# A transformer layer over sixteen sequences: the twelve middle steps written out instead of looped three times

### Which function is being tuned?

```python
q, k, v = X @ Wq.T + bq, X @ Wk.T + bk, X @ Wv.T + bv
scores = where(j > i, -inf, q @ k.T / sqrt(E))
x = layernorm(X + softmax(scores, axis=-2) @ v)      # softmax over the queries i
# experts: 8 routed (2 chosen, in one of two groups of four, by sigmoid scores and bias), and one shared
h = relu(x @ up.T) ** 2
out = layernorm(x + routed_and_weighted(h) @ down + shared(h) @ shared_down)
```

### Which lines change?

The sequence number of every step becomes a constant of the program. The loops over turns go away on all five streams (SyncE, GpSimd, ScalarE, VectorE, TensorE), and twelve steps stand one behind the other. The work of a step, its order on every engine and its buffers stay.

```diff
-        def seq(turn, n):
-
-            return Seq(turn * 4 + n, n % 4, n % 2, turn * 2 + n // 2)
-
-        s = [seq(0, n) for n in range(SEQ)]
+        s = [Seq(k, k % 4, k % 2, k // 2) for k in range(SEQ)]
...
-            for k in range(4):
+            for k in range(SEQ + 3):
                 if k >= 3:
                     store(s[k - 3])
-                load(s[k + 2])
-            with sp.Fori(1, SEQ // 4 - 1) as turn:
-                for n in range(4):
-                    store(seq(turn, n - 3))
-                    load(seq(turn, n + 2))
-            for k in range(SEQ - 4, SEQ + 3):
-                store(s[k - 3])
                 if k + 2 < SEQ:
                     load(s[k + 2])
...
-            with dve.Fori(1, SEQ // 4) as turn:
-                for n in range(4):
-                    step(seq(turn, n), seq(turn, n - 1), seq(turn, n - 2), seq(turn, n - 3))
+            for k in range(4, SEQ):
+                step(s[k], s[k - 1], s[k - 2], s[k - 3])
```

More of the change, by code:

```diff
@@ L351, in _ @@
             y_rstd(s[3])
-            with pool.Fori(1, SEQ // 4) as turn:
-                for n in range(4):
-                    step(seq(turn, n), seq(turn, n - 1), seq(turn, n - 2), seq(turn, n - 3))
+            for k in range(4, SEQ):
+                step(s[k], s[k - 1], s[k - 2], s[k - 3])
             routing_weight(s[SEQ - 2])
@@ L503, in _ @@
             exponentials(s[3], 3)
-            with act.Fori(1, SEQ // 4) as turn:
-                for n in range(4):
-                    step(seq(turn, n), seq(turn, n - 1), seq(turn, n - 2), seq(turn, n - 3))
+            for k in range(4, SEQ):
+                step(s[k], s[k - 1], s[k - 2], s[k - 3])
             square(s[SEQ - 3], 3)
@@ L1150, in _ @@
             up_block(s[1], 5)
-            with pe.Fori(1, SEQ // 4) as turn:
-                for n in range(4):
-                    step(seq(turn, n), seq(turn, n - 1), seq(turn, n - 2), seq(turn, n - 3))
+            for k in range(4, SEQ):
+                step(s[k], s[k - 1], s[k - 2], s[k - 3])
             attend(s[SEQ - 1])
```

### Where does the old version spend its time?

How to read it: one execution, slowest core, us unless ns; L and a number is a source line. 1 busy time by engine, 2 the same in 40 slices (tenths; PEclk the granted TensorE clock), 3 DMA queues, 4 the chain that set the end, 5 groups by cost and what they waited for, 6 DMA issues and landing times.

```text
span 302.7 us, 7409 instructions
## 1 busy us (share of the span) xinstructions
PE 286.5 (95%) x2108; PEld 225.6 (75%) x2108; DVE 250.5 (83%) x945; ACT 160.9 (53%) x374; POOL 86.2 (28%) x191
## 2 busy tenths in 40 slices
PE   6988999999999999998999999998999999999990
PEld 6664778877778777876787777876877878786780
DVE  0479988798989798868989899869998989898964
ACT  2145656566563756637365655635665563736740
POOL 2002313242314233221333322133332214234211
PEclk9999999999999999999999999999999999999997
DMA  4412111030302103030120303030030301001011
GB/s 119 160 38 69 39 34 35 3 105 2 105 3 58 50 0 106 1 106 0 38 67 0 105 0 104 1 82 24 1 105 0 105 0 35 1 1 37 1 53 53
DMA packets 20670, 13.96 MB, mean 46 GB/s; under 512 B 1440, under 2 KB 18336, under 8 KB 20640
## 3 DMA queue, kind: packets, MB, share of 16 engines
q1 hardware_dynamic: 20064, 13.32, 15.2%
q10 hardware_dynamic: 576, 0.33, 0.4%
HBM read 9.45 MB, written 4.19 MB: 45 GB/s over the span
## 4 chain that ended last, share of the span: by engine, by line
PE 74%; DVE 9%; issue 7%; ACT 4%; POOL 2%; DMA 1%; POOLq 0%; DVEq 0%; SPq 0%
PE bank_y L1058 21%; PE bank_h L1050 17%; PE bank_o L1006 11%; PE bank_s L993 9%; PE bank_a L971 4%; DVE g_sb L648 3%; PE bank_b L1033 2%; ACT rootT L426 2%; PE bank_a L985 2%; PE bank_b L985 2%; DVE stats L694 2%; PE bank_b L1024 1%; ACT probsT L394 1%; PE bank_o L945 1%; DMA wk_sb<-Wk 1%
## 5 line engine op out<-in xcount | busy, mean ns | idle before, releaser
L1058 PE MATMUL bank_y<-down_sb,r 128*128 128x128 f32 x768 | 102.9, 279 | 0.1
L1058 PEld LDWEIGHTS bank_y<-down_sb,r 128*128 128x128 f32 x768 | 94.0, 192 | 11.7 <-issue 7.0
L437 ACT ACTIVATE r<-g_sb 128x512 f32<-128x512 f32 x96 | 59.9, 627 | 32.0 <-PE bank_y L1058 20.7
L1050 PE MATMUL bank_h<-x1T,up_parts 128*128 128x512 f16 x276 | 74.5, 379 | 1.7
L648 DVE SCALAR_TENSOR_TENSOR g_sb<-bank_h,rootT 128x512 f32<-128x512 f32 x60 | 39.5, 677 | 10.5 <-ACT rootT L426 10.2
L993 PE MATMUL bank_s<-xT,wT 128*128 128x512 f32 (+3 forms) x120 | 43.2, 445 | 1.8 <-ACT probsT L394 1.8
L1006 PEld LDWEIGHTS bank_o<-vn,probsT 128*128 128x128 f32 x320 | 38.0, 192 | 5.9 <-issue 5.7
L1050 PEld LDWEIGHTS bank_h<-x1T,up_parts 128*128 128x128 f16 x276 | 25.8, 98 | 18.6 <-DVE g_sb L648 4.7
L394 ACT ACTIVATE probsT<-bank_s,shift 128x512 f32<-128x512 f32 (+3 forms) x60 | 31.8, 534 | 13.8 <-DVE shift L671 13.6
L326 POOL TENSOR_TENSOR vn<-v_sb,prob_inv 128x512 f32<-128x512 f32 x15 | 15.6, 1040 | 80.1 <-DVE prob_inv L676 80.1
L1006 PE MATMUL bank_o<-vn,probsT 128*128 128x128 f32 x320 | 38.4, 275 | 0.0
(11 more groups left out here) (113 smaller groups left out, 376.5 us busy)
## 6 DMA issues: line engine op xcount, KB each, us to landing
x_sb<-X SPq DMA_DIRECT2D x16, 256.0 KB, 3.2
out<-z_out SPq DMA_DIRECT2D x16, 256.0 KB, 2.4
xT<-XT SPq DMA_DIRECT2D x15, 256.0 KB, 2.8
up_sb<-up SPq DMA_DIRECT2D x1, 384.0 KB, 4.0
down_sb<-down SPq DMA_DIRECT2D x1, 384.0 KB, 5.4
xT<-XT ACTq DMA_DIRECT2D x1, 256.0 KB, 3.4
wq_sb<-Wq SPq DMA_DIRECT2D x1, 64.0 KB, 3.0
wk_sb<-Wk SPq DMA_DIRECT2D x1, 64.0 KB, 3.2
```

Of the source, the lines that this page charges most:

```text
L437: act.activation(r2[b % 3][:], g_sb[b % 2][:], ACT.Square).then_inc(r2_set, 1)
L1050: last = pe.matmul(up_bank(q, b)[:], up_parts[:, w, b], x1T[q.par][:, x], start=(n == 0), stop=(n == 2))
L1058: last = pe.matmul(bank_y[:, t * E:(t + 1) * E], r2[b % 3][:, t * P:(t + 1) * P], down_sb[:, b], start=(b == 0 and t == 0), stop=(b == NB ...
```

### How fast was the old version?

| what | before |
| --- | --- |
| median of 3 runs | 304.6 us (303.53 to 304.75) |
| profiled execution: its time, its span | 304.65 us, 302.7 us |
| instructions in the profile | 7409 |
| busy: PE, VectorE (DVE), ScalarE (ACT), GpSimd (POOL) | 95%, 83%, 53%, 28% of the span |
| mean granted TensorE clock | 0.993 of full speed |
| instruction queues: packets, MB | 9, 0.15 and 21, 0.17 |

### Did it help?

The edit saved 0.83% of the run time.

| what | before | after |
| --- | --- | --- |
| median, 6 runs each | 304.59 us (303.53 to 304.78) | 301.82 us (301.17 to 302.75) |
| profiled execution: its time, its span | 304.65 us, 302.7 us | 301.17 us, 299.2 us |
| instructions in the profile | 7409 | 6600 |
| busy: PE, DVE, ACT, POOL | 95%, 83%, 53%, 28% | 95%, 84%, 53%, 29% |
| instruction queues: packets, MB | 9, 0.15 and 21, 0.17 | 17, 0.28 and 17, 0.14 |

The ratio of the times is 0.9917, with a 95% interval from 0.9893 to 0.9940: the change makes the kernel faster by 2.8 us.

What follows compares the result with a forecast made beforehand. The prediction took TensorE to bound the twelve steps; removing 1.40 + 1.27 = 2.67 us behind the jumps gave 304.6 - 2.7 = 301.9 us. It expected 302.0 us, between 300.9 and 303.6 us.

Steps and rivals of the forecast that it cites:

- TensorE bounds the steps, so register work is hidden: Ordinary step inside a turn: PE busy 17.21 of 17.35 us, so removing register work can win at most 0.14 us per step.
- Two steps lose 1.40 and 1.27 us because VectorE stands still behind the jump: First two steps of a later turn: 18.75 and 18.62 us instead of 17.35 us; straight code removes 2.67 us.
- Nothing else on the path moves, so a straight step is like the ordinary one: All twelve steps: matmuls, order and buffers stay, so each straight step should match turn one's first step, 17.34 us.
- Instruction supply could make straight code slower, at 1.3 us in every step: Rival, twelve straight steps: VectorE waits for instructions in each, giving 317.5 us; slower by over 0.5% had chance 0.08.
- the sum's 301.9 us: Whole kernel: 304.6 us before, less 2.7 us from the steps behind jumps, gives 301.9 us.

### Why was the prediction right?

The main cause of the 2.8 us is VectorE's wait for its own instructions behind the two jumps of its loop (2.99 and 2.87 us from jump to target). VectorE as straight code alone, with all other loops kept, took 301.89 us where the kernel before took 304.36 us; with VectorE's loop alone put back, the changed kernel took 304.84 us. The other engines' loops and all the register counts cost nothing that shows in the time.

The prediction went by these points:

- **TensorE bounds the steps, so register work is hidden.** Right. PE is busy for 17.21 us of a step before and after. 809 instructions fewer stand in the profile (6600 against 7409), and no step got shorter that did not begin a turn.
- **Two steps lose 1.40 and 1.27 us because VectorE stands still behind the jump.** Right in place and size. By the starts of the steps the loss was 1.41 and 1.29 us, and both steps are now as long as the others. The way of the delay was right too: statistics, shifts, exponentials, then PE's wait for a score bank, 0.86 us before and gone after.
- **Nothing else on the path moves, so a straight step is like the ordinary one.** This is the step that was a little off: a step takes 17.38 us as straight code and took 17.35 us inside a turn. Over the eleven steps between the first and the last start that is some 0.3 us, so 2.37 us came back rather than 2.67 us. VectorE causes it: the kernel with straight code on VectorE alone has 17.38 us, and the one with short turns on VectorE, straight code on the others, 17.35 us. It stands in the chain of waits between PE's transposes and the next up block. This is the chain of the kernel with straight code on VectorE alone, from 137.9 to 140.5 us (start, us, what):

```profile
138.29 0.59 ACT rootT L426
138.89 0.03 issue
138.91 0.05 DVEq L176
138.97 0.04 issue
139.01 0.70 DVE g_sb L648
```

and this is that of the kernel with short turns, from 139 to 142 us:

```profile
139.15 0.59 ACT rootT L418
139.74 0.03 issue
139.77 0.02 DVEq L176
139.79 0.04 issue
139.84 0.70 DVE g_sb L639
```

  VectorE's queue takes 0.05 us before the gated product, not 0.02 us: a wait instruction, 0.05 us long in all twelve steps with straight code and 0.02 us in all twelve with short turns. PE waits for that product, and stands idle for 0.17 and 0.14 us ahead of the up block behind it, in each of the twelve steps. Why the wait instruction takes longer in straight code is left open.
- **Instruction supply could make straight code slower, at 1.3 us in every step.** It didn't: no step exceeds 17.38 us. The prediction took the wait behind the jump for one on instructions, and that held: instruction supply is what the loop paid for. It did not say that the length of a turn decides. A turn of VectorE holds 417 instructions; with turns of two steps, 212 instructions, VectorE jumped five times instead of twice and the kernel took 301.63 us, as little as straight code.

Beside these measurements: the Trainium skill's page "Runtime: NRT & Kernel Launch", section "Instruction fetch mechanics", says that instructions are fetched ahead in order only, and that a taken branch whose target lies outside the pages at hand must wait for a DMA fetch. The trace agrees: a fetch of 8192 bytes starts 1.05 us after VectorE's jump, and the next instruction comes 2.99 us after it. The same section gives most engines room for 512 instructions and TensorE room for 2048. By the first figure alone VectorE's turn of 417 would have fitted, and it did not; in a kernel of nothing but loops of memsets a turn of 300 already waited, and the measurement decides. TensorE's turn of 1110 instructions agrees with the second: the 16384-byte fetches, put down to TensorE because no other stream is long enough for all of them, stop from 119 to 272 us in the kernel before, while it goes round its loop.

The measured difference of the medians, 2.77 us, lies above the 2.37 us of the steps; the single runs spread over 1.6 us after and 1.25 us before, so the 0.4 us between the two says nothing. That the median came within 0.1 us of the sum's 301.9 us is thus partly luck: the steps gave back 0.3 us less than the sum had, and the spread of the runs made up for it.

### What carries over to other kernels?

A loop's price is read behind its jump, engine by engine: look for an idle time that ends with "issue" on the first instructions of a turn, and for an instruction fetch on the DMA queues that ends inside it. Here only the engine with a turn too long to be kept paid (417 instructions on VectorE; 210 on ScalarE paid nothing, nor did 1110 on TensorE), so writing out that one stream, or shortening its turn to 212, is worth as much as writing out all five. Whether 2.9 us of idle time on such an engine reach the end depends on the work that the bounding engine has in stock: here 1.3 to 1.4 us of each did, and with VectorE's loop put back into the changed kernel, where the jumps took 3.42 and 3.31 us, 1.6 to 1.7 us.

### What was not expected of the hardware?

In a kernel that has nothing but loops of memsets on VectorE, the time from the jump to its target is a step, not a slope: 0.3 us behind turns of 100 and 200 memsets, 2.75 to 3.0 us behind 300, 400 and 500. The turns of 300 wait another 2.05 to 2.28 us six memsets later, which those of 400 and 500 don't.

Straight code isn't quite free of fetches either. In the loops of memsets the turns of 300 show idle times of 0.32 to 0.34 us at intervals of 128 instructions, in the middle of straight code; a repeated turn of 200 shows none. In the layer's straight code no such idle time reached the steps.

The beginning of the kernel has two lengths. The twenty warm-up matmuls behind the first projection, in the timeline of the kernel before:

```profile
9.45 2.31 PE L945 MATMUL bank_o<-warm 128*128 128x128 bf16 x20
```

of the kernel after:

```profile
9.26 1.32 PE L931 MATMUL bank_o<-warm 128*128 128x128 bf16 x20
```

and of the changed kernel with VectorE's loop put back:

```profile
9.23 2.28 PE L936 MATMUL bank_o<-warm 128*128 128x128 bf16 x20
```

The profile gives the granted clock as 1.00 in the stretches from 8 to 12 us of all three, but that isn't a reading throughout: the trace's record of the granted clock begins at 11.60 us in the execution before, at 9.32 us in the one after and at 11.31 us with VectorE's loop put back, and the profile counts 1.00 where no record stands. In all three the warm-up matmuls start 107 ns apart until about the time at which that record begins, at 1.00, and some 55 ns apart from then on: half the pace, the lower of the clock's two levels (1.2 GHz), and then the upper (2.4 GHz). So TensorE came to its full clock 2.28 us earlier in the execution after, and these matmuls give 0.99 of the 1.20 us by which the beginning differs; another 0.19 us is there already at the first matmul that waits for a transfer (4.45 and 4.26 us). Up to 9.2 us TensorE ran the same matmuls in both; why the clock rose earlier in one is open.

Among the five traces of the layer the record begins early (9.28 and 9.32 us) in the two kernels with straight code on VectorE and late (11.31 to 11.60 us) in the three with a loop there, so the traces alone don't show that the change has no part in it. The times speak against a steady gain: the profiled executions differ by 3.5 us of span, beginning included, while the medians differ by 2.77 us with an interval from 1.8 to 3.3 us, and with straight code on VectorE alone, again 3.5 us in the profiled spans, by 2.47 us with an interval from 1.4 to 3.0 us. The kernel after ran with spans from 299.2 to 300.7 us in its own six executions, so the beginning is taken for a difference from run to run.
